# The row scaling of the last 24 pairs of edge tiles on GpSimd, in a graph attention kernel

## The chip, the cores and the metric

One core of a Trainium2 chip runs the whole program. The metric is the device time of one execution in microseconds, the median of several runs. The engines are named as in the profile: PE (TensorE, with PEld for its weight loads), DVE (VectorE), ACT (ScalarE), POOL (GpSimd) and SP (SyncE, which here only issues DMAs). All five work through their own instruction queue in order and meet at semaphores.

## The reference

A graph network of two attention layers is followed by a block with softmax slices; both add to a residual. What matters here is the edge stage of an attention layer. There are 6,250 nodes and 106,250 edges, sorted by destination, 4 heads of 64 features:

```python
e = jax.nn.leaky_relu(el[src] + er[dst], NEG_SLOPE)
ex = jnp.exp(e - segment_max(e, dst)[dst])
a = ex / segment_sum(ex, dst)[dst]
out = segment_sum(a[:, :, None] * feat[src], dst)
out = relu(out + bias)
```

So each edge fetches the feature row of its source, multiplies it with its own weight `a` (one number a head), and the products are summed by destination.

## The kernel before

The program runs in order: constants and weights, an encoder, the edge stage of layer 1, the edge stage of layer 2 (both are the function `edges`), and the slice stage `slice_block`. Each is a block that all engines enter and leave together.

In `edges` the edges lie in 832 tiles of 128. 32 tiles are a batch, so there are NB = 26 batches, and two neighbouring tiles are a pair (the code says duo), 16 pairs in a batch. Each engine has its own loop over batches; the first and the last two batches are written out, so that their number is known when the program is built, the others run in a hardware loop.

For each tile POOL issues an indirect DMA (L858) that gathers 128 table rows (256 features and 8 scores) into `rows[q]`, q being the parity of the batch. It waits, four tiles at a time, until the batch two before has been scaled (`scaled_ready`), as that frees the buffer; so it runs about a batch and a half ahead.

For each batch the weights are prepared while the batch before is summed. ACT picks the scores when the whole batch has been gathered (`pick`, L1168). Then a chain of small steps passes between PE and DVE: scores turned, maxima and sums scanned, carried over tiles by small matmuls, a reciprocal (L1034), the weights (L1038), which PE turns (L1277) into `wt[q]`, a part of a PSUM bank. Last come the `fades`, which ACT copies to SBUF (`copy_fades`, L1178); that releases the next batch's first scaling on DVE. The steps stand in each engine's instructions at fixed places between the tiles: the table at the end of `prep` gives the place, for instance 13 for the addition on DVE, after tile 13's turn.

For each pair, DVE does four things in this order, one pair ahead of PE:

- `make_window` (L1051), 128x256: which edge belongs to which of the 128 nodes from the tile's first on. It compares `iota`, in PSUM, with `rel`, in SBUF;
- `fix` of a tile (L1065), two instructions of one column each: joins the sum of a node that crosses from one tile into the next. It waits for the ACT copy of that tile and for its own predecessor (`fixed`);
- `scale` (L1055), 128x512: `rows` times `wt`, into one of four held buffers `scaled`. It raises `scaled_ready`, on which PE waits (L1293);
- `fix` of the pair's other tile.

PE then multiplies `scaled` with `window` for each tile of the pair (L1297, shown as eight matmuls a pair) into one of four PSUM banks `p_part`, and ACT copies 127 of the 128 columns into `acc` (L1192). PE takes a bank again when its tile has been copied and fixed. Every 8 tiles ACT, and every 4 pairs DVE, load the next tiles' node numbers into registers (`bases`).

After the last fix the block ends, and the slice stage begins with ACT's relu (L1491).

Of the kernel before, what the change touches and what calls it, by code (L numbers as in the profile page):

```python
# [5 lines left out]
ALU = mybir.AluOpType  # L6
# [8 lines left out]
P = 128  # L15
# [11 lines left out]
PAIRS = NB // 2  # L27
DUOS = TPB // 2
DUOS_HELD = 4
EPP = EP // P  # L30
ROW = D + 2 * HEADS
NW = NT * P + P
# [21 lines left out]
def sems(nc, ctx, *names):  # L54
    return [ctx.enter_context(nc.semaphore(n)) for n in names]


def known_below(j, n):

    return isinstance(j, int) and j < n  # L60


def a_tile(j):
# [630 lines left out]
def edges(c, layer):  # L694
# [8 lines left out]
    with ExitStack() as ctx:  # L703
# [3 lines left out]
        def two(name, shape, dt=F32):  # L707
            return [sb(f"{name}{i}", shape, dt) for i in range(2)]
# [48 lines left out]
        moved, row_in, scanned = sems(nc, ctx, *(f"{n}_{layer}" for n in ("er_moved", "row_in", "scanned")))  # L757
        gathered = sems(nc, ctx, *(f"gathered{i}_{layer}" for i in range(2)))
        loaded = sems(nc, ctx, *(f"batch_in{i}_{layer}" for i in range(2)))

        HELD_FE = 6
        if layer == 1:
# [30 lines left out]
        def by_pe(b, name):  # L793
            return b * len(PE_PREP) + PE_PREP.index(name) + 1
# [4 lines left out]
        def slot(q, p):  # L799
            return (q * DUOS + p) % DUOS_HELD  # L800

        HELD = 2 * DUOS_HELD

        with nc.Block(no_gpsimd_drain=True) as block:
            @block.sync
# [39 lines left out]
            @block.gpsimd  # L845
            def _(pool):
                nc.gpsimd.indirect_dma_start(
                    out=first_row[:], out_offset=None, in_=d[f"table{layer}"],
                    in_offset=bass.IndirectOffsetOnAxis(ap=c.first_id[:], axis=0)).then_inc(row_in, 16)
                with pool.Fori(0, PAIRS) as k:  # L850
                    for q in range(2):
                        b = 2 * k + q
                        pool.wait_ge(idx_ready, b + 1)
                        for s in range(TPB):
                            if s % 4 == 0:
                                pool.wait_ge(scaled_ready, b * DUOS + s // 2 + 2)
                            pool.nop(nofuse=True)
                            nc.gpsimd.indirect_dma_start(  # L858
                                out=rows[q][:, s, :], out_offset=None, in_=d[f"table{layer}"],
                                in_offset=bass.IndirectOffsetOnAxis(ap=idx_now[q][:, s:s + 1], axis=0)  # L860
                            ).then_inc(gathered[q], 16)
                if layer == 1:
                    pool.wait_ge(start_ready, 1)
                    for j in range(NT):
                        n = TAIL if j == NT - 1 else P
                        pool.wait_ge(fe_ready, j + 1)
                        pool.nop(nofuse=True)
                        nc.gpsimd.indirect_dma_start(
                            out=d["er_start2"], out_offset=bass.IndirectOffsetOnAxis(ap=start_i[0:n, j:j + 1], axis=0),
                            in_=fe[j % HELD_FE][0:n, D + HEADS:ROW], in_offset=None).then_inc(scattered[j % HELD_FE], 16)  # L870
                    for r in range(HELD_FE):
                        pool.wait_ge(scattered[r], 16 * len(range(r, NT, HELD_FE)))

            @block.vector
            def _(dve):
# [172 lines left out]

                def make_window(k, q, p, by):
                    dve.wait_ge(mm_done, 2 * k + 2)  # L1050
                    V.tensor_tensor(window[:, slot(q, p)], iota[by].unsqueeze(1).broadcast_to([P, 2, P]),  # L1051
                                    c.rel[:, bass.ds(2 * k, 2)].unsqueeze(2).broadcast_to([P, 2, P]), ALU.is_equal)

                def scale(q, p):
# [19 lines left out]
                def batch(b, q, ahead, more=False):  # L1074
                    steps = prep(b + 1, 1 - q) if ahead else {}
                    if more:
                        dve.wait_ge(gathered[q], (b + 2 - q) * 8 * TPB)
                        index(b + 2, q)
                    for p in range(DUOS):
                        k = b * DUOS + p  # L1080
                        old = 2 * k - 2
                        if p == 0:
                            if not known_below(b, 1):
                                at = bases(old, 2)
                        elif p % 4 == 1:
                            at = bases(old, 8 if p + 4 <= DUOS else 2 * (DUOS - p))
                        to = (q, p + 1) if p + 1 < DUOS else (1 - q, 0)
                        of = (q, 2 * p - 2) if p > 0 else (1 - q, TPB - 2)
                        scales = ahead or p + 1 < DUOS
                        fixes = p > 0 or not known_below(b, 1)  # L1090
                        u = 2 * ((p - 1) % 4) if p > 0 else 0
                        if scales:
                            make_window(k + 1, *to, q)
                        if fixes:
                            fix(old, *of, at[u])
                        for step in steps.get(2 * p, ()):
                            step()
                        if scales:
                            if p + 1 == DUOS:
                                dve.wait_ge(prep_by_act, by_act(b + 1, "fades"))  # L1100
                            scale(*to)
                        if fixes:
                            fix(old + 1, of[0], of[1] + 1, at[u + 1])
                        for step in steps.get(2 * p + 1, ()):
                            step()
                        if layer == 1 and not ahead:
                            for j in FEATURES_AT.get(2 * p - 2, []) + FEATURES_AT.get(2 * p - 1, []):
                                features(j)
                    if not ahead:
                        at = bases(ET - 2, 2)  # L1110
                        fix(ET - 2, q, TPB - 2, at[0])
                        fix(ET - 1, q, TPB - 1, at[1])
                        if layer == 1:
                            for t in range(TPB - 2, TPB + 1):
                                for j in FEATURES_AT[t]:
                                    features(j)
# [37 lines left out]
            def _(act):  # L1154
# [10 lines left out]
                def prep(b, q):  # L1165
# [9 lines left out]

                    def copy_fades():
                        act.wait_ge(prep_by_pe, by_pe(b, "fades"))
                        A(fades[q][:].rearrange("p a t -> p (a t)"), p_fade,  # L1178
                          ACT.Copy).then_inc(prep_by_act, 1)
                    return {12: pick, 19: probs, 29: copy_fades}  # L1180
# [34 lines left out]
            def _(pe):  # L1215
# [71 lines left out]
                def batch(b, q, ahead):  # L1287
                    steps = prep(b + 1, 1 - q) if ahead else {}
                    for s in range(TPB):
                        i = b * TPB + s  # L1290
                        if s % 2 == 0:
                            pe.wait_ge(scaled_ready, b * DUOS + s // 2 + 1 + 2 * DUOS)
                        pe.wait_ge(copied, i + 1)  # L1293
                        pe.wait_ge(fixed, i + 1)
                        at = slot(q, s // 2)
# [709 lines left out]
```

## Time and profile before

| | us |
|---|---|
| median of 3 runs (lowest to highest) | 3064.25 (3058.41 to 3065.03) |
| profiled execution, its own time | 3063.06 |
| its span, first to last instruction | 3060.9 |
| PE busy | 2188.7 |
| DVE busy | 2168.1 |
| POOL busy | 1874.1 |
| ACT busy | 1033.2 |

The edge stage of layer 2 runs from about 1614 us to 2711 us of the span. In the timelines below a row gives start, duration, engine, line, operation and how many such instructions were merged; in brackets stands how long the engine had been idle before it, and what ended that. Instructions of DVE and ACT overlap by a little: the next often starts before the last has quite ended, so work is best counted from start to start.

### The profile page before, as it was taken

What the parts mean: (1) busy time and instruction counts of PE and PEld (TensorE: products, weight loads), DVE (VectorE), ACT (ScalarE), POOL (GpSimd) and SP (SyncE); (2) the same over time, 40 slices, a digit from 0 to 9 for tenths busy, and PEclk for the clock granted to TensorE, in tenths of its full rate; (3) what the DMA queues carried; (4) which work ended last, traced back from release to release, by engine and by line L of the source; (5) the groups of instructions that cost most, each with busy time, mean ns of one, the idle gap of its engine ahead of it and who ended that gap; (6) DMA issues with size and microseconds to landing.
All of it is one profiled execution on the core that took longest, in us unless ns stands there. A gap on an engine that the chain in (4) does not pass through costs nothing. (4 is left out here: it accounts for less than half of the span.)

```text
span 3060.9 us, 59315 instructions
## 1 busy us (share of the span) xinstructions
PE 2188.7 (72%) x10990; PEld 1793.5 (59%) x10990; DVE 2168.1 (71%) x8175; ACT 1033.2 (34%) x2722; POOL 1874.1 (61%) x1982
## 2 busy tenths in 40 slices
PE   7999991566666666666683566666766666679999
PEld 4666661455556555556572455565665555556668
DVE  6777764677778777777764677777777777777742
ACT  3555550233333333333330233333333333344420
POOL 1222226777777777777657777777777777514433
PEclk9999995777777777777795777777777777789989
DMA  4111114444444444444325444444444444312204
GB/s 145 45 45 45 45 39 139 112 112 113 112 111 112 112 113 112 112 112 112 91 89 151 113 112 112 112 112 111 113 112 112 112 113 112 85 56 66 62 29 141
DMA packets 167522, 303.35 MB, mean 99 GB/s; under 512 B 44371, under 2 KB 110165, under 8 KB 166790
## 3 DMA queue, kind: packets, MB, share of 16 engines
q0 software_dynamic: 84864, 228.80, 28.2%
q1 hardware_dynamic: 80278, 71.66, 7.6%
q14 instruction: 192, 1.57, 0.2%
q10 hardware_dynamic: 2160, 0.86, 0.1%
q8 instruction: 28, 0.46, 0.1%
HBM read 268.07 MB, written 33.08 MB: 98 GB/s over the span
## 5 line engine op out<-in xcount | busy, mean ns | idle before, releaser
L858 POOL DMA_INDIRECT rows<-table,idx_now x1664 | 1580.6, 950 | 506.9 <-issue 480.7
L1297 PE MATMUL p_part<-window,scaled 128*128 128x128 f32 x6656 | 1237.6, 351 | 221.6 <-DVE scaled L1055 139.5
L1297 PEld LDWEIGHTS p_part<-window,scaled 128*128 128x128 f32 x6656 | 1109.1, 254 | 311.8 <-ACT acc L1192 161.2
L1192 ACT ACTIVATE acc<-p_part 128x254 f32 x1664 | 637.2, 383 | 1232.7 <-PE p_part L1297 1140.7
L1055 DVE TENSOR_TENSOR scaled<-rows,p_w 128x512 f32<-128x512 f32 x832 | 565.4, 680 | 58.4 <-ACT fades L1178 58.4
L1065 DVE SCALAR_TENSOR_TENSOR acc<-acc,fades,p_part 128x1 f32 x3328 | 556.0, 208 | 32.9 <-ACT acc L1192 25.1
L1051 DVE TENSOR_TENSOR window<-p_w,rel 128x256 f32<-128x256 f32 x832 | 349.1, 420 | 125.2 <-PE p_part L1297 71.5
L459 POOL DMA_INDIRECT er_start<-fe,start_i x49 | 48.9, 999 | 308.0 <-DVE fe L544 308.0
L1248 PE MATMUL p_e<-ident,el 128*128 128x128 f32 x52 | 20.5, 394 | 283.8 <-ACT el L1168 283.8
L942 DVE TENSOR_TENSOR e<-p_e,er_now 128x128 f32<-128x128 f32 x52 | 15.2, 292 | 252.5 <-PE p_e L1248 252.5
L633 PE MATMUL p_z<-w1a,xnT 128*128 128x512 f32 x392 | 186.6, 598 | 0.5 <-ACT xnT L579 0.5
L650 PE MATMUL p_fe<-fused,yT 128*128 128x264 f32 x784 | 182.6, 386 | 2.5 <-ACT yT L594 2.5
L1248 PEld LDWEIGHTS p_e<-ident,el 128*128 128x128 f32 x52 | 8.7, 167 | 293.8 <-issue 293.8
L594 ACT ACTIVATE yT<-p_zT,ln_b,ln_g 128x128 f32<-128x128 f32 x392 | 147.4, 465 | 52.1 <-PE p_zT L642 52.1
L650 PEld LDWEIGHTS p_fe<-fused,yT 128*128 128x128 f32 x784 | 145.1, 190 | 25.4 <-ACT yT L594 2.8
L1476 POOL TENSOR_TENSOR low<-logit,top 128x512 f32<-128x512 f32 x49 | 51.1, 1042 | 168.4 <-DVE top L1438 168.4
L1277 PE MATMUL p_w<-ident,weight 128*128 128x128 f32 x52 | 18.9, 364 | 145.0 <-DVE weight L1038 145.0
L1168 ACT ACTIVATE el<-rows 128x128 f32<-128x128 f32 x52 | 16.1, 309 | 301.9 <-DMA rows<-table,idx_now 301.7
L633 PEld LDWEIGHTS p_z<-w1a,xnT 128*128 128x128 f32 x392 | 71.4, 192 | 66.7 <-issue 64.4
L1277 PEld LDWEIGHTS p_w<-ident,weight 128*128 128x128 f32 x52 | 8.2, 158 | 154.4 <-issue 154.4
L1564 PE MATMUL p_sum<-xm,sw 128*128 128x258 f32 (+1 forms) x392 | 94.3, 384 | 3.9 <-POOL sw L1468 3.9
L1556 PE MATMUL bank<-wc,x2T 128*128 128x512 f32 x196 | 94.5, 605 | 0.6 <-ACT x2T L1506 0.5
(298 smaller groups left out, 2509.4 us busy)
## 6 DMA issues: line engine op xcount, KB each, us to landing
rows<-table,idx_now POOLq DMA_INDIRECT x1664
table<-fe SPq DMA_DIRECT2D x49, 132.0 KB, 1.8
table<-fe_next SPq DMA_DIRECT2D x49, 132.0 KB, 1.9
x_rows<-xm SPq DMA_DIRECT2D x49, 128.0 KB, 1.7
x<-x_rows SPq DMA_DIRECT2D x49, 128.0 KB, 2.2
x<-in_x SPq DMA_DIRECT2D x48, 128.0 KB, 2.1
jx<-in_x SPq DMA_DIRECT2D x48, 128.0 KB, 2.2
out<-y SPq DMA_DIRECT2D x48, 128.0 KB, 1.7
```

Source lines behind the costliest of these rows:

```text
L594: a = A(yT[q][:, k * P:(k + 1) * P], p_zT[:, h, i * P:(i + 1) * P], ACT.Relu, bias=c.ln_b[:, k:k + 1], scale=c.ln_g[:, k:k + 1])
L633: M(p_z[q][:, h, :], xnT[q][:, k * P:(k + 1) * P], c.w1a[:, k, cols], start=k == 0, stop=False)
L650: m = M(p_fe[:, 0:ROW], yT[q][:, k * P:(k + 1) * P], c.fused[:, k, :], start=k == 0, stop=k == 7)
L858: nc.gpsimd.indirect_dma_start(out=rows[q][:, s, :], out_offset=None, in_=d[f"table{layer}"], in_offset=bass.IndirectOffsetOnAxis(ap=idx_n ...
L1051: V.tensor_tensor(window[:, slot(q, p)], iota[by].unsqueeze(1).broadcast_to([P, 2, P]), c.rel[:, bass.ds(2 * k, 2)].unsqueeze(2).broadcast ...
L1055: V.tensor_tensor(scaled[:, slot(q, p)].rearrange("p u (h f) -> p u h f", h=HEADS), rows[q][:, 2 * p:2 * p + 2, 0:D].rearrange("p u (h f) ...
L1065: o = V.scalar_tensor_tensor(out=col, in0=col, scalar=fades[q][:, a, s:s + 1], in1=p_part[s % RING][:, a * P:a * P + 1], op0=ALU.mult, op1 ...
L1192: A(c.acc[:, :, bass.ds(at[s % 8] + 1, P - 1)], p_part[s % RING][:, 0:2 * P].rearrange("p (a n) -> p a n", a=2)[:, :, 1:P], ACT.Copy).then ...
L1297: m = M(p_part[s % RING][:, a * P:(a + 1) * P], scaled[:, at, s % 2, a * P:(a + 1) * P], window[:, at, s % 2, :], start=True, stop=True)
L1476: nc.gpsimd.tensor_tensor(low[q][:], logit[q][:], wide(top[q][:]), ALU.subtract).then_inc(low_ready, 1)
L1556: m = M(p_l[:], x2T[j % 2][:, k, :], c.wc[:, k, :], start=k == 0, stop=k == 1)
L1564: m = M(p_sum[s][:, 0:D + 2], sw[q][0:n, s * P:(s + 1) * P], xm[0:n, j % XM, :], start=j == 0, stop=j == NT - 1)
```

## The change

In layer 2 the scaling of pairs 8 to 15 of the last batch but one (NB-2), and of all 16 pairs of the last batch (NB-1), is taken out of DVE's instructions and put behind the last gather in POOL's. POOL can't read PSUM, so in every batch of layer 2 ACT first copies the turned weights from PSUM to a new SBUF tile `wt_kept`, ahead of its copy of the fades. For the 24 pairs DVE's window raises `scaled_ready`, and PE waits for POOL's own semaphore too. Everything else on DVE is as before, its wait for the last batch's fades among it.

```diff
+        if layer == 2:
+            (pool_scaled,) = sems(nc, ctx, "pool_scaled")
+            wt_kept = two("wt_kept", [P, BP])
+        def by_pool(b, p):
+            if layer == 1:
+                return False
+            return known(b, NB - 2) and p >= POOL_FROM or known(b, NB - 1)
+        def pool_scales(b, p):
+            return p - POOL_FROM + 1 + (DUOS if known(b, NB - 1) else 0)
...
+                if layer == 2:
+                    for b in (NB - 2, NB - 1):
+                        q = b % 2
+                        for p in range(DUOS):
+                            if not by_pool(b, p):
+                                continue
+                            pool.wait_ge(prep_by_act, by_act(b, "fades"))
+                            pool.wait_ge(mm_done, 2 * (b * DUOS + p) + 2)
+                            nc.gpsimd.tensor_tensor(
+                                scaled[:, slot(q, p)].rearrange("p u (h f) -> p u h f", h=HEADS),
+                                rows[q][:, 2 * p:2 * p + 2, 0:D].rearrange("p u (h f) -> p u h f", h=HEADS),
+                                wt_kept[q][:, 2 * HEADS * p:2 * HEADS * (p + 1)].rearrange("p (u h) -> p u h", h=HEADS).unsqueeze(
+                                    3).broadcast_to([P, 2, HEADS, HID]), ALU.mult).then_inc(pool_scaled, 1)
...
                         if scales:
-                            make_window(k + 1, *to, q)
+                            w = make_window(k + 1, *to, q)
+                            if by_pool(next_b, next_p):
+                                w.then_inc(scaled_ready, 1)
...
                             if p + 1 == DUOS:
                                 dve.wait_ge(prep_by_act, by_act(b + 1, "fades"))
-                            scale(*to)
+                            if not by_pool(next_b, next_p):
+                                scale(*to)
...
                         act.wait_ge(prep_by_pe, by_pe(b, "fades"))
+                        if layer == 2:
+                            A(wt_kept[q][:], wt[q], ACT.Copy)
                         A(fades[q][:].rearrange("p a t -> p (a t)"), p_fade,
                           ACT.Copy).then_inc(prep_by_act, 1)
...
                             pe.wait_ge(scaled_ready, b * DUOS + s // 2 + 1 + 2 * DUOS)
+                            if by_pool(b, s // 2):
+                                pe.wait_ge(pool_scaled, pool_scales(b, s // 2))
```

## Rows read from the trace of the kernel before

**Rows 1.** Stretches: bounds, length, busy us of PE, PEld, DVE, ACT, POOL; clock, DMA.
```profile
2600.00:2640.00 40.00, 27.20 (x142) 24.02 (x142) 30.17 (x126) 12.95 (x36) 30.25 (x33) 0.74 0.41 109
2662.85:2674.30 11.45, 9.57 (x41) 8.64 (x41) 9.85 (x43) 4.00 (x12) 0.00 (x0) 0.50 0.00 0
2674.30:2684.44 10.14, 6.71 (x41) 6.16 (x42) 8.43 (x34) 3.18 (x9) 0.00 (x0) 0.84 0.00 1
2684.44:2711.02 26.58, 19.45 (x134) 16.40 (x132) 24.34 (x101) 13.03 (x35) 0.00 (x0) 0.98 0.00 1
```

**Rows 2.** The page's groups by cost: the gathers of both layers, with their idle time.
```profile
L858 POOL DMA_INDIRECT rows<-table,idx_now x1664 | 1580.6, 950 | 506.9 <-issue 480.7
```

**Rows 3.** Timeline: the last gather, and ACT's pick of the last batch's scores.
```profile
2658.77 0.95 POOL L858 DMA_INDIRECT rows<-table,idx_now  x1 [0.30 <-issue]
2662.85 0.31 ACT L1168 ACTIVATE el<-rows 128x128 f32<-128x128 f32 x1 [6.72 <-DMA rows<-table,idx_now]
```

**Rows 4.** Waits from 2656 to 2712 us: who for whom, total us, times, longest.
```profile
PE p_part L1297 <- DVE scaled L1055: 5.5, 15, 0.7
```

**Rows 5.** Timeline of the last batch: one pair's work, and a window behind a register load.
```profile
2689.93 0.42 DVE L1051 TENSOR_TENSOR window<-p_w,rel 128x256 f32<-128x256 f32 x1
2690.27 0.33 DVE L1065 SCALAR_TENSOR_TENSOR acc<-acc,fades,p_part 128x1 f32 x2
2690.52 0.68 DVE L1055 TENSOR_TENSOR scaled<-rows,p_w 128x512 f32<-128x512 f32 x1
...
2691.12 0.34 DVE L1065 SCALAR_TENSOR_TENSOR acc<-acc,fades,p_part 128x1 f32 x2
2691.22 0.38 ACT L1192 ACTIVATE acc<-p_part 128x254 f32 x1 [0.18 <-ACT acc L1192]
...
2691.25 1.16 PE L1297 MATMUL p_part<-window,scaled 128*128 128x128 f32 x8 [0.28 <-DVE scaled L1055]
2691.37 0.42 DVE L1051 TENSOR_TENSOR window<-p_w,rel 128x256 f32<-128x256 f32 x1
...
2692.55 0.33 DVE L1065 SCALAR_TENSOR_TENSOR acc<-acc,fades,p_part 128x1 f32 x2
...
2693.03 0.43 DVE L1051 TENSOR_TENSOR window<-p_w,rel 128x256 f32<-128x256 f32 x1
```

**Rows 6.** Timeline of the weights' preparation for the last batch.
```profile
2669.63 4.63 PE L1297 MATMUL p_part<-window,scaled 128*128 128x128 f32 x20
...
2676.22 0.67 DVE L1055 TENSOR_TENSOR scaled<-rows,p_w 128x512 f32<-128x512 f32 x1
...
2679.09 0.68 DVE L1055 TENSOR_TENSOR scaled<-rows,p_w 128x512 f32<-128x512 f32 x1
...
2684.22 0.22 ACT L1178 ACTIVATE fades<-p_carry 128x64 f32<-128x64 f32 x1
```

**Rows 7.** Timeline of DVE's last fixes: the last but two, and the last.
```profile
2709.22 0.35 DVE L1065 SCALAR_TENSOR_TENSOR acc<-acc,fades,p_part 128x1 f32 x2 [0.20 <-DVE acc L1065]
...
2710.67 0.35 DVE L1065 SCALAR_TENSOR_TENSOR acc<-acc,fades,p_part 128x1 f32 x2 [0.20 <-DVE acc L1065]
```

**Rows 8.** Timeline of POOL in the slice stage, its first three instructions there.
```profile
2729.78 1.04 POOL L1476 TENSOR_TENSOR low<-logit,top 128x512 f32<-128x512 f32 x1 [70.07 <-DVE top L1438]
2733.05 1.04 POOL L1476 TENSOR_TENSOR low<-logit,top 128x512 f32<-128x512 f32 x1 [2.23 <-DVE top L1438]
2734.20 1.04 POOL L1468 TENSOR_TENSOR sw<-ex,sscale 128x512 f32<-128x512 f32 x1
```

**Rows 9.** Two lines of the slice stage: shortest, median and longest instruction in ns.
```profile
L1417 DVE TENSOR_TENSOR xm<-bank,jx x49: 409/411/426, 2713.9 to 2906.4; 128x256 f32<-128x256 f32 x49
L1695 POOL TENSOR_TENSOR xb<-x,b_out x49: 720/723/727, 2949.5 to 3053.2; 128x256 f32<-128x256 f32 x49
```

**Rows 10.** Timeline of ACT: a copy of 128x128 that reads PSUM, with the one before.
```profile
2672.11 0.28 ACT L1173 ACTIVATE alpha<-full_max,carry 128x1 f32<-128x1 f32 x1
2672.30 0.27 ACT L1174 ACTIVATE p_e<-down 128x128 f32<-128x128 f32 x1
```

More of the change, by code:

```diff
@@ L29 @@
 DUOS_HELD = 4
+POOL_FROM = 8
 EPP = EP // P
@@ L60, in known_below, with known @@
     return isinstance(j, int) and j < n
+def known(j, n):
+    return isinstance(j, int) and j == n
 def a_tile(j):
@@ L1050, in make_window @@
                     dve.wait_ge(mm_done, 2 * k + 2)
-                    V.tensor_tensor(window[:, slot(q, p)], iota[by].unsqueeze(1).broadcast_to([P, 2, P]),
+                    return V.tensor_tensor(window[:, slot(q, p)], iota[by].unsqueeze(1).broadcast_to([P, 2, P]),
                                     c.rel[:, bass.ds(2 * k, 2)].unsqueeze(2).broadcast_to([P, 2, P]), ALU.is_equal)
@@ L1091, in batch @@
                         u = 2 * ((p - 1) % 4) if p > 0 else 0
+                        next_b, next_p = (b, p + 1) if p + 1 < DUOS else (b + 1, 0)
                         if scales:
-                            make_window(k + 1, *to, q)
+                            w = make_window(k + 1, *to, q)
+                            if by_pool(next_b, next_p):
+                                w.then_inc(scaled_ready, 1)
                         if fixes:
```

## The prediction, made before the changed kernel ran

> **What bounds the kernel now.** I read the stretches first, then POOL's costliest group, then the timeline of the end of the edge stage. The stretches [rows 1] show two regimes. Up to the last gather POOL is the bound: one gather takes 0.95 us and the next follows 0.30 us later [rows 2, 3], so a batch of 32 takes 40.0 us, and in such a stretch DVE is busy for 30.2 of 40 us [rows 1]. All of layer 2 but its end goes at that pace; nothing that DVE saves there would show. The last gather ends at 2659.72 and its rows have landed when ACT picks the scores at 2662.85, after a wait of 6.72 us [rows 3]. From there POOL does nothing [rows 1]. At that moment DVE has just scaled pair 7 of batch NB-2, as it stands still at the addition that follows tile 13's place. So the change's 24 pairs are all that is left, and 48.2 us of stage (2662.85 to 2711.02) without a gather.
>
> These 48 us split at the last batch's fades, which end at 2684.44 [rows 6]. In the first part (21.6 us) the last batch's weights are prepared beside pairs 8 to 15; PE runs at the granted clock 0.50 (1.2 GHz) up to 2674.3 and at 0.84 on average behind it [rows 1]. In the second part (26.6 us, clock 0.98, so 2.4 GHz nearly throughout) only the pair loop runs, and DVE is busy for 24.3 of 26.6 us [rows 1]. The waits say the same: PE waits for `scaled`, 15 times [rows 4]. DVE bounds the loop: window to fix 0.34 us, fix to scale 0.25, scale to fix 0.60, fix to window 0.25, together 1.44, and 0.23 more where node numbers are loaded [rows 5].
>
> **The change part by part: the second part, 16 pairs.** Removed from DVE are 16 scales of 0.60 us from start to start [rows 5]. They don't give 9.6 us, as two other limits lie close below.
>
> First DVE itself. A fix waits for its predecessor's end; two that follow each other directly start 0.35 + 0.20 = 0.55 us apart [rows 7]. So far the scale filled that gap. Without it a pair takes 0.34 + 0.55 + 0.25 = 1.14 us: of each 0.60, 0.30 is left as gain.
>
> Second POOL. A multiplication of 128x512 there takes 1.04 us, and two in a row start 1.15 us apart (2733.05 and 2734.20), that with two semaphore waits each, as the new ones have [rows 8]. Third ACT: a tile takes 0.38 + 0.18 = 0.56 us [rows 5], a pair 1.13. PE is busy 1.16 us a pair [rows 5], partly pipeline. So four engines end up between 1.13 and 1.16 us a pair where 1.44 was, and the register loads decide which is last.
>
> Count from the fades' end, F. POOL: first scale from F + 0.1 to F + 1.15, so PE starts pair 0 about 0.45 later than DVE's 0.69 us scaling let it, and pair 15 at F + 1.15 + 15 x 1.15 = F + 18.4. DVE: window 1 starts about F + 0.3; its 14 steps to window 15 take 14 x 1.14 = 16.0, three register loads of 0.23 and one of 0.46 (the fourth, read as its neighbours) 1.15, and about 0.55 is lost at the start to copies that POOL's pace delays: window 15 at F + 18.0, and PE could start at F + 18.45. The two agree. From window 15 on DVE has 0.34, three fixes 0.55 apart, then from 2709.22 on what it has now, 1.45 us to the start of the last fix and 0.35 for that [rows 7]: 0.34 + 1.65 + 1.45 + 0.35 = 3.8. End at F + 21.8, where it is F + 26.58 now [rows 1]: **4.8 us gained**.
>
> **The first part, up to the fades.** Eight scales, 4.8 us of DVE, go to POOL, which stands free at 2659.72 and can do pairs 8, 9 and 10 while everybody waits for the rows to land. They take 3 x 1.15 = 3.5 us, and the wait lasts 3.1, until 2662.85 [rows 3]; later ones follow when their buffer is free, each well ahead of its tile. But F hangs on the chain of small steps between DVE and PE, and there most of the 4.8 doesn't count. Pair 8's scale stands between the scans and the maxima that PE waits for: 0.6. Pairs 9 to 12 fall beside PE's block of 20 matmuls, 4.63 us at clock 0.50 [rows 6]; the chain's next matmuls are queued behind that block, and DVE's fixes wait for its copies: nothing. Pairs 13 and 14 [rows 6] stand in series ahead of the reciprocal and the weights: 1.2. Pair 15 and pair 0 come after the chain's last DVE step: nothing. **1.8 us gained.**
>
> Added there: ACT copies 128x128 weights out of PSUM before the fades. The nearest row, the exponential of the same shape from PSUM to PSUM, takes 0.27 us and starts 0.19 after the instruction ahead of it [rows 10]; I take 0.2, with 0.1 and 0.3 as ends. It delays F, so **0.2 is lost**; DVE's last fix of batch NB-2 and POOL's first scale queue behind it. In the other 25 batches the same copy is hidden: DVE has about 10 us of slack a batch under the gathers [rows 1], and the gathers don't feel it either: when a batch's first gather goes out, it waits for pair 1 of the batch two before, of which pair 7 is scaled by then. The price without that cover would be 25 x 0.2 = 5 us.
>
> **Sum.** 4.8 + 1.8 - 0.2 = 6.4 us. Against the profiled execution: 3063.06 - 6.4 = 3056.7. Its time is 1.2 below the median of the runs, so 3064.25 - 6.4 = 3057.8. What follows, the slice stage, moves forward by the same amount.
>
> **What the trace doesn't show, bounded.** (a) POOL's multiplication reads `rows` with a gap between the two tiles of a pair. At the low end it costs what two rows of its size show, 1.04; at the high end it is two pieces of 256, each as dear as the 0.72 of that size [rows 9], 1.45 and 1.55 from start to start. That would cost 15 x 0.40 = 6 us and leave a gain of 0.4. I take 1.04: same size, same broadcast operand. (b) PE's extra wait: nothing if it fits in the 0.28 us that PE idles a pair [rows 5], else some 0.05 (PE starts 0.05 after the scale's end there) on 16 pairs, 0.8. I take nothing. (c) Leaving the gather loop: POOL's first multiplication may come 0.1 or 0.3 us after the gather [rows 3]; nothing either way, since PE takes pair 8 only after 2666. (d) PE's clock: if the shorter pause before the weights keeps it at 2.4 GHz, or the chain is not held by PE, up to the other 3 us of the first part come free; if the clock is at 1.2 GHz for three more pairs of the last batch, each costs about 0.9 (2.05 against 1.15), 2.7.
>
> The multiplication itself costs 1.04 us on POOL where DVE takes 0.68 [rows 5, 8], 1.53 times as much. The Trainium skill, GPSIMD Engine Reference, section "Engine selection", advises against elementwise two-input work on GpSimd, as it is about 2 times slower there; worked out by that, an estimate, a scale would take 1.36 us, a pair 1.47, and the gain would shrink from 6.4 to 1.6 us. By the row of the same size it is not so dear.
>
> **The rivals.**
>
> *POOL is dearer than its rows, or the four engines hinder each other.* With limits at 1.13 to 1.16 us each little delay shows. At 1.3 us a pair (halfway between 1.15 and 1.44) 2.3 us go, at the 1.55 of (a) 6. Gain 0.4 to 4: 3060.3 to 3063.9, within 0.2%. For it: no row shows four engines so close together. Against: four buffers and four banks lie between them. Chance 0.22.
>
> *The first part gives more*, by (d): gain 8 to 9.5, 3055 to 3056. Chance 0.10.
>
> *Slower: DVE and POOL block each other.* POOL would multiply for 90% of the last 20 us, DVE would read and write SBUF beside it all the time. If each scale took twice as long, 2.2 us from start to start, pair 15 would start 15 x 1.05 = 15.7 us later: 3064.25 - 6.4 + 15.7 = 3073.6. The point from which it decides is a pair period of about 1.6 us. Against it: in the slice stage POOL's 49 additions and DVE's 49 residual additions vary by 7 and 17 ns [rows 9], though the latter read SBUF and PSUM like the window does and run both beside POOL and alone. The Trainium skill, GPSIMD Engine Reference, section "Specifications", has the two engines share SBUF interfaces, with contention against DVE instructions that have two SBUF inputs or use both ports; by that rule the loop's window, with one input in PSUM, stays clear of it, and the constant durations agree. Chance 0.05.
>
> *It does nothing*: the scales leave DVE, but something else sets the pace at today's 1.44 us, or the end of the block waits for a queue that I don't see. 3064.25. Chance 0.05.
>
> **How the numbers follow.** The forecast, a gain of 5 to 8 us, has 0.58. 0.2%, or 6.1 us, is about what a measurement can tell from no change, and the sum is just above it; so of the 0.58 I give 0.42 to a gain over 6.1 and 0.16 to one below. With the 0.10 of the second rival that makes faster 0.52; same 0.16 + 0.22 + 0.05 = 0.43; slower 0.05. The range: below, the largest gain (9.5) from the median, 3054.8, and some 3 more, as half the spread of the three runs (3058.41 to 3065.03) is 3.3: 3051.8. Above, a gain of 2 from the median, 3062.3, which leaves out the dearest POOL and the slower case.
>
> **What would show it.** POOL: 24 multiplications of 1.04 us, three of them before 2663.3, the last 16 at 1.15 apart. The fades end about 1.6 us earlier, at 2682.8. In the last batch windows 1.15 to 1.2 us apart instead of 1.44; two fixes 0.55 apart. The last fix ends near 2704.6. Unchanged: the gathers at 1.25, ACT's pick at 2662.85, the slice stage's length. Wrong it would be if POOL's row were longer than 1.2, if DVE's window or fix grew beside it, or if the chain to the fades were shortened by much more or less than 1.8.

## The result, and the profile after

Over 13 runs of each kernel the median went from 3061.97 us to 3056.74, **5.2 us less**: the ratio is 0.9982, interval 0.9973 to 0.9990. The forecast was 6.4 us less. The gain is clear of noise, as the interval excludes 1, but at 0.18% it lies just under the 0.2% at which the forecast had put the limit of a clear change, on the side that had got 0.43.

The profiled execution took 3051.38 us with a span of 3049.6, against 3060.9 before, so 11.3 us less. That is twice what the medians show, and one has to see first where it lies. The pick of the last batch's scores (ACT) opens the first part; the end of the last fades copy, called F, closes it and opens the second; the end of DVE's last fix closes the second part; the slice stage runs from there to the end of the span.

| us | pick | pick to F | F to last fix | last fix to end of span |
|---|---|---|---|---|
| before | 2662.85 | 21.59 | 26.58 | 349.88 |
| after | 2662.22 | 19.48 | 23.22 | 344.68 |
| less | 0.63 | 2.11 | 3.36 | 5.20 |

The page of the kernel after, its groups by cost: DVE's scales (L1087) are 808 where 832 windows stand, so 24 are gone, and the gathers answer to [rows 2].
```profile
L877 POOL DMA_INDIRECT rows<-table,idx_now x1664 | 1579.5, 949 | 506.9 <-issue 477.9
L1087 DVE TENSOR_TENSOR scaled<-rows,p_w 128x512 f32<-128x512 f32 x808 | 549.9, 681 | 59.4 <-ACT fades L1216 59.4
L1083 DVE TENSOR_TENSOR window<-p_w,rel 128x256 f32<-128x256 f32 x832 | 349.9, 421 | 126.1 <-PE p_part L1337 70.0
```
The stretches after, the two parts (PE, PEld, DVE, ACT, POOL busy with their counts, then the granted clock, DMA share and GB/s), and the first part again in two pieces:
```profile
2662.22:2681.70 19.48, 14.69 (x86) 13.22 (x86) 14.30 (x68) 7.36 (x23) 5.21 (x5) 0.77 0.00 1
2681.70:2704.92 23.22, 18.60 (x129) 16.53 (x128) 16.24 (x85) 12.96 (x34) 16.22 (x16) 1.00 0.01 1
...
2662.22:2672.70 10.48, 8.81 (x41) 7.98 (x41) 7.48 (x38) 4.12 (x13) 3.86 (x4) 0.57 0.00 0
2672.70:2681.70 9.00, 5.87 (x45) 5.24 (x45) 6.82 (x32) 3.23 (x11) 1.35 (x2) 1.00 0.01 3
```
Beside the stretches of before [rows 1], the second part has DVE down from 24.34 to 16.24 us busy, POOL up from nothing to 16.22, and no engine busy throughout: the loop is now held by waits between engines and by something that isn't counted as busy.

POOL's timeline from the last gather on, and the waits from 2656 to 2705 us (who for whom, total us, times, longest):
```profile
2658.14 0.95 POOL L877 DMA_INDIRECT rows<-table,idx_now  x1 [0.30 <-issue]
2659.10 3.05 POOL L889 TENSOR_TENSOR scaled<-rows,wt_kept 128x512 f32<-128x512 f32 x3
2664.99 1.04 POOL L889 TENSOR_TENSOR scaled<-rows,wt_kept 128x512 f32<-128x512 f32 x1 [2.85 <-PE p_part L1337]
...
2681.77 12.05 POOL L889 TENSOR_TENSOR scaled<-rows,wt_kept 128x512 f32<-128x512 f32 x12 [6.48 <-ACT fades L1216]
2694.12 2.17 POOL L889 TENSOR_TENSOR scaled<-rows,wt_kept 128x512 f32<-128x512 f32 x2 [0.29 <-PE p_part L1337]
```
```profile
POOL scaled L889 <- PE p_part L1337: 8.9, 7, 2.8
...
DVE window L1083 <- PE p_part L1337: 3.2, 6, 0.7
DVE acc L1097 <- DVE acc L1097: 3.0, 15, 0.2
```
Three multiplications stand before the pick, as forecast. But twelve in a row take 12.05 us, 1.00 from start to start, not 1.15, and at 2694 POOL stands and waits for PE to free a buffer. POOL is ahead; it is not what the loop waits for. In place of PE's waits for `scaled` [rows 4] stand DVE's waits for its own last fix, 15 of 0.2 us, and its windows' waits "for PE".

DVE's timeline after tells what those windows really wait for: two pairs without a load of node numbers, then one with.
```profile
2686.24 0.35 DVE L1097 SCALAR_TENSOR_TENSOR acc<-acc,fades,p_part 128x1 f32 x2 [0.20 <-DVE acc L1097]
2686.51 0.42 DVE L1083 TENSOR_TENSOR window<-p_w,rel 128x256 f32<-128x256 f32 x1
2686.84 0.33 DVE L1097 SCALAR_TENSOR_TENSOR acc<-acc,fades,p_part 128x1 f32 x2
2687.38 0.35 DVE L1097 SCALAR_TENSOR_TENSOR acc<-acc,fades,p_part 128x1 f32 x2 [0.20 <-DVE acc L1097]
2687.64 0.42 DVE L1083 TENSOR_TENSOR window<-p_w,rel 128x256 f32<-128x256 f32 x1
2687.98 0.33 DVE L1097 SCALAR_TENSOR_TENSOR acc<-acc,fades,p_part 128x1 f32 x2
2688.51 0.35 DVE L1097 SCALAR_TENSOR_TENSOR acc<-acc,fades,p_part 128x1 f32 x2 [0.20 <-DVE acc L1097]
2689.31 0.42 DVE L1083 TENSOR_TENSOR window<-p_w,rel 128x256 f32<-128x256 f32 x1 [0.45 <-PE p_part L1337]
...
2698.99 0.35 DVE L1097 SCALAR_TENSOR_TENSOR acc<-acc,fades,p_part 128x1 f32 x2 [0.20 <-DVE acc L1097]
2700.02 0.42 DVE L1083 TENSOR_TENSOR window<-p_w,rel 128x256 f32<-128x256 f32 x1 [0.68 <-PE p_part L1337]
```
A plain pair is 1.13 us from window to window (2686.51 to 2687.64), with the two fixes 0.53 to 0.54 apart: that step of the prediction held. But where node numbers are read, the window comes 0.80 us after the second fix (2688.51 to 2689.31) instead of 0.27, and the last time 1.03 (2698.99 to 2700.02). That is 0.53 more three times and 0.76 once, **2.35 us**, where the prediction had put 1.15. PE, which the wait names, had freed those buffers some pairs earlier; what stands at these places in the program is the register load.

### The profile page after: what moved, and what is told of

It is laid out like the page before. It is cut to its first block and busy times, and to the rows that moved or that the text cites. A ratio compares the mean times of both kernels' runs of the same rounds, so it can differ in the third digit from the quotient of the medians.

```text
span 3049.6 us, 59389 instructions
## 1 busy us (share of the span) xinstructions
PE 2189.2 (72%) x10990; PEld 1795.5 (59%) x10990; DVE 2155.2 (71%) x8151; ACT 1039.0 (34%) x2748; POOL 1897.6 (62%) x2006
## 5 line engine op out<-in xcount | busy, mean ns | idle before, releaser
L1087 DVE TENSOR_TENSOR scaled<-rows,p_w 128x512 f32<-128x512 f32 x808 | 549.9, 681 | 59.4 <-ACT fades L1216 59.4
L1516 POOL TENSOR_TENSOR low<-logit,top 128x512 f32<-128x512 f32 x49 | 51.1, 1042 | 122.3 <-DVE top L1478 122.3
```

The lines of the kernel that those rows point to most:

```text
L1087: V.tensor_tensor(scaled[:, slot(q, p)].rearrange("p u (h f) -> p u h f", h=HEADS), rows[q][:, 2 * p:2 * p + 2, 0:D].rearrange("p u (h f) ...
```

## The experiments

Each diff is against the changed kernel. None of these kernels changes what is computed. All their stretches stand in one table. The runs come from several chips, on which the kernel before took from 3061.4 to 3068.2 us, so the times are compared by the ratio to the kernel before on the same chip, where there is one. The clock is the mean granted clock from pick to F.

| kernel | pick to F | clock | F to last fix | last fix to end | median or single us | ratio |
|---|---|---|---|---|---|---|
| before | 21.59 | 0.66 | 26.58 | 349.88 | 3061.97 | 1 |
| before_again | 20.84 | 0.75 | 26.59 | 349.88 | 3069.72 | |
| after | 19.48 | 0.77 | 23.22 | 344.68 | 3056.74 | 0.9982 |
| after_again | 19.44 | 0.77 | 23.21 | 344.50 | 3055.51 | 0.9984 |
| after_third | 21.77 | 0.50 | 23.23 | 349.02 | 3056.54 | 0.9978 |
| last_only | 22.32 | 0.65 | 23.22 | 345.92 | 3057.81 | |
| eight_only | 19.48 | 0.77 | 26.25 | 344.98 | 3054.52 | |
| copies_only | 22.22 | 0.66 | 26.58 | 347.96 | 3062.66 | 0.9999 |
| pool_slower | 21.78 | 0.50 | 23.21 | 348.82 | 3058.28 | |
| pool_slowest | 21.77 | 0.50 | 23.96 | 344.35 | 3057.31 | |
| window_two_sbuf | 20.96 | 0.66 | 26.45 | 347.05 | 3058.30 | |
| loads_early | 20.53 | 0.67 | 22.49 | 349.57 | 3057.41 | 0.9987 |
| loads_stall32 | 21.16 | 0.66 | 21.14 | 349.29 | 3061.31 | 0.9977 |
| loads_stall_again | 19.62 | 0.77 | 21.14 | 349.21 | 3054.21 | 0.9971 |

How far a column can be trusted shows in the repeats. From F to the last fix, kernels that agree in it agree to 0.02 us (after three times, last_only, pool_slower), so a tenth there is an effect. From pick to F the changed kernel alone gives 19.44 to 21.77, and the clock goes with it: those that carry its first part have 21.77 or 21.78 at 0.50, 20.53 to 21.16 at 0.66 or 0.67, and 19.44 to 19.62 at 0.77. A like mean doesn't make a like course either, as the clock can be low at another place. The slice stage, which no experiment touches, gives 344.35 to 349.88. So the second part is read from profiles, the first part step by step with the clock beside it, and whole kernels from timed runs.

**Each half alone: last_only** scales only the last batch's 16 pairs on POOL, **eight_only** only the eight pairs of the batch before it, **copies_only** none, so that the weights' copies stand alone.
```diff
-            return known(b, NB - 2) and p >= POOL_FROM or known(b, NB - 1)
+            return known(b, NB - 1)                              # last_only
+            return known(b, NB - 2) and p >= POOL_FROM           # eight_only
+            return False                                         # copies_only
...
```


> GpSimd scales the 16 pairs of the last batch alone; pairs 8 to 15 of the batch before go back to VectorE. If the two parts of the change add up (theory A): from ACT's last pick to the end of the last batch's fades as before plus the copy, 21.6 + 0.2 = 21.8 us; from there to the last fix as in the changed kernel, 23.2 us; 45.0 together, against 48.2 before and 42.7 changed. If GpSimd's head start in the batch before matters to the last batch (theory B), the second part is longer than 23.7 us.

> GpSimd scales pairs 8 to 15 of the last batch but one alone. Theory A: pick to fades 19.5 us as in the changed kernel, fades to last fix 26.6 us as before; 46.1 together. If the earlier fades are not due to the eight scales but to TensorE's clock in that one execution (theory B), pick to fades is 20.2 or more: 21.6 before, less the 1.6 that was forecast net.

> ACT's copies of the weights stay in all 26 batches, GpSimd scales nothing. Theory A: the copies are hidden under the gathers in all but the last batch; pick to fades 21.8 us, fades to last fix 26.6, whole time within 0.1% of before. Theory B: every batch pays its 0.15 to 0.2 us: 4 to 5 us slower, gathers further apart than 1.25 us on the mean of a batch.

last_only has the whole gain of the second part, 23.22, and eight_only the first part of the changed kernel, 19.48, with 26.25 behind it; that is 0.33 below before, as a pause of 0.3 us that stands there in before (below) is missing from this stretch. Each gain stands in its own stretch. copies_only gave 3062.66 us against 3064.04, ratio 0.9999, interval 0.9990 to 1.0009: the copies cost nothing that can be measured, so the cover that the prediction named in the other 25 batches holds. Its profile has 22.22 from pick to F, 0.63 above before, more than the 0.2 forecast for the copy, and its rows tell why:
```profile
2681.79 1.07 PE L1337 MATMUL p_part<-window,scaled 128*128 128x128 f32 x4
2684.97 0.27 ACT L1215 ACTIVATE wt_kept<-p_w 128x128 f32<-128x128 f32 x1
2685.13 0.23 ACT L1216 ACTIVATE fades<-p_carry 128x64 f32<-128x64 f32 x1
```
The fades start 0.16 after the copy, near the 0.2 forecast. The four matmuls ahead of those that make the fades took 1.07 us here, at a clock of 0.54, and 0.67 in the execution of before, at 0.96: most of the 0.63 is the clock and not the copy.

**Is POOL a limit?** A memset ahead of each scale of the last batch makes POOL's pair 1.14 us long (128 elements wide) or 1.36 (384).
```diff
+            pad = sb("pad", [P, DUOS, 128])                      # pool_slowest: 384
...
+                                if known(b, NB - 1):
+                                    nc.gpsimd.memset(pad[:, p, :], 0.0)
```


> As the changed kernel, with one more instruction of GpSimd ahead of each of the last batch's 16 scales (a memset of 128x128, about 0.2 us). Theory A: GpSimd has slack in the last batch, VectorE's fixes and loads of node numbers set the pace; fades to last fix 23.2 to 23.9 us. Theory B: GpSimd sets the pace, and 16 x 0.2 to 0.3 us show: 26.4 to 28 us.

> As the changed kernel, with a memset of 128x384 (about 0.4 us) ahead of each of the last batch's scales on GpSimd; the memset of a third of that size changed nothing (23.21 us from the fades to the last fix). Theory A (GpSimd decides once a pair takes it longer than VectorE's 1.2 us): 1.04 + 0.4 = 1.35 to 1.45 us a pair, 16 of them and 4 us to the last fix: 25.3 to 27 us. If GpSimd's pace doesn't reach the end at all (theory B): 23.2 again.

With 1.14 us a pair, the period that the prediction had taken, the second part is 23.21, unchanged. With 1.36 it is 23.96, 0.74 longer. POOL's instructions then follow each other without a pause, so it sets the pace:
```profile
2705.89 0.42 POOL L889 MEMSET pad<- 128x384 f32 x1
2706.27 1.04 POOL L892 TENSOR_TENSOR scaled<-rows,wt_kept 128x512 f32<-128x512 f32 x1
2707.25 0.42 POOL L889 MEMSET pad<- 128x384 f32 x1
2707.63 1.04 POOL L892 TENSOR_TENSOR scaled<-rows,wt_kept 128x512 f32<-128x512 f32 x1
```
The first multiplication starts 0.08 us behind F, the last one 15 x 1.36 = 20.4 later; with its own 1.04 and the 2.48 from its end (2708.67) to that of the last fix (2711.15) this makes 24.0. By the same sum POOL would reach 23.2 at (23.2 - 0.08 - 1.04 - 2.48) / 15 = 1.31 us a pair, an estimate from these rows. In the changed kernel it takes 1.00. 23.96 lies between the two expectations, which had counted a longer tail, and the first rival, POOL dearer than its rows, is refuted: 24 multiplications took 1041 to 1055 ns.

**Can DVE and POOL block each other?** In the last two batches of layer 2 the window reads its row of numbers from SBUF instead of PSUM, so that both its inputs lie in SBUF.
```diff
-                    return V.tensor_tensor(window[:, slot(q, p)], iota[by].unsqueeze(1)...
+                    return V.tensor_tensor(window[:, slot(q, p)], (c.iota[:] if late else iota[by]).unsqueeze(1)...
```


> As the changed kernel, but the windows that are made in the last two batches read the node numbers' ramp from SBUF in place of PSUM, so that VectorE's window has two inputs in SBUF beside GpSimd's multiplications. Theory A (the two engines share SBUF interfaces for such instructions): windows or multiplications that overlap take longer than their 0.42 and 1.04 us, windows in stretches without a multiplication stay at 0.42; fades to last fix above 24 us. Theory B (no contention on this chip's traffic): 0.42 and 1.04 everywhere and 23.2 us as in the changed kernel.

Times of one line: shortest, median and longest in ns, first and last start; the first row is the 15 windows behind F, the second POOL's multiplications.
```profile
L1083 DVE TENSOR_TENSOR window<-iota,rel x15: 420/469/1111, 2683.9 to 2705.7; 128x256 f32<-128x256 f32 x15
L889 POOL TENSOR_TENSOR scaled<-rows,wt_kept x24: 1036/1042/1257, 2659.1 to 2701.7; 128x512 f32<-128x512 f32 x24
```
And the same two lines of the kernel after:
```profile
L1083 DVE TENSOR_TENSOR window<-p_w,rel x15: 417/419/425, 2682.6 to 2701.2; 128x256 f32<-128x256 f32 x15
L889 POOL TENSOR_TENSOR scaled<-rows,wt_kept x24: 1041/1042/1055, 2659.1 to 2698.1; 128x512 f32<-128x512 f32 x24
```
With the operand in PSUM the window takes 417 to 425 ns beside POOL; with both in SBUF the twelve windows that met a multiplication took 0.47 to 1.11 us, the three that met none 0.42. A multiplication took up to 1257 ns instead of 1055, and twelve in a row 13.51 us instead of 12.05. The second part is 26.45, within 0.13 of before: the gain of the last batch is gone. The slower rival is a real mechanism, and it is the operand in PSUM that keeps this loop's windows out of it. The Trainium skill, GPSIMD Engine Reference, section "Specifications", says that GpSimd's SBUF interfaces are shared with VectorE and contended by instructions with two SBUF inputs; the trace agrees, and gives the price here: 3.2 us on 16 pairs.

One small instruction of the changed kernel was longer beside POOL too. In the preparation of the last batch DVE multiplies `is_tile` with `alpha`, both in SBUF (L1033, L1001 before). Its rows in before, in after and in after_third, with POOL's multiplication beside it:
```profile
2674.02 0.24 DVE L1001 TENSOR_SCALAR tile_ends<-is_tile,alpha 128x32 f32<-128x32 f32 x1
...
2671.97 1.04 POOL L889 TENSOR_TENSOR scaled<-rows,wt_kept 128x512 f32<-128x512 f32 x1 [0.30 <-PE p_part L1337]
2672.69 0.36 DVE L1033 TENSOR_SCALAR tile_ends<-is_tile,alpha 128x32 f32<-128x32 f32 x1
...
2674.09 1.04 POOL L889 TENSOR_TENSOR scaled<-rows,wt_kept 128x512 f32<-128x512 f32 x1 [0.67 <-PE p_part L1337]
2674.44 0.72 DVE L1033 TENSOR_SCALAR tile_ends<-is_tile,alpha 128x32 f32<-128x32 f32 x1
```
In the four profiles whose POOL is idle there it takes 0.23 or 0.24 us. In the ten in which POOL multiplies it takes 0.32 to 0.72 and ends 0.03 to 0.04 behind the end of the multiplication, every time. (In earlier batches, beside the gathers, it reached 0.49 in before as well.) That it waits for POOL here is read from these ends; no run moved it out of the way.

**The register loads.** Two edits move them. loads_early reads the next node numbers between the two fixes of the pair before. loads_stall32 reads all 32 of the last batch while DVE stands still in the preparation of that batch (6.6 us at the addition behind PE in the kernel after).
```diff
                         if early and (p % 4 == 0 or p + 1 == DUOS):          # loads_early
+                            at_next = bases(old + 2, min(8, 2 * (DUOS - p - 1)) or 2)
...
                         if layer == 2 and known(b, NB - 2) and p == 6:       # loads_stall32
+                            for i in range(0, KEPT, 8):
+                                kept.extend(bases((NB - 1) * TPB + i, 8))
...
```


> As the changed kernel, but in the last batch VectorE loads the node numbers of the next four pairs between the two fixes of a pair, where it waits for its own predecessor anyway, and not behind the second fix. Theory A (VectorE's loads in the open cost 0.53 us three times and 0.76 once): windows 1.13 us apart throughout, fades to last fix 20.8 to 21.6 us against 23.2, whole time 1.5 to 2.4 us below the changed kernel. Theory B (ACT, at 0.56 us a tile, is the pace): less than 0.5 us gained.

> The changed kernel once more, for a second trace beside the others. The same edge stage: pick to fades 19.5 us, fades to last fix 23.2 us. The slice stage was 5.2 us shorter in its first trace than in that of before, on the same instructions: if that is a difference between executions (theory A), it comes out anywhere from 344 to 350 us here and in the other runs; if the change causes it (theory B), 344.7 here and about 350 where GpSimd scales nothing.

> As the changed kernel, but VectorE loads all 32 node numbers of the last batch into registers in its pause of 6.6 us before the last addition that waits for gathered rows, and none in the last batch. Theory A (the loads are the term that the forecast took too small, 0.53 us three times, 0.76 once, and one more before the last two fixes): windows 1.13 to 1.14 us apart throughout, fades to last fix 20.6 to 21.4 us against 23.2, with ACT at 0.56 us a tile as the next limit. Theory B (the loads only fill a pause that something else ends): 22.5 us as with the loads between the fixes. The whole time follows by 1.8 to 2.6 us, if TensorE's clock in the first part is the same.

loads_early gave 22.49, 0.72 less than after_again on the same chip (23.21), between the two expectations. Its timeline shows why moving the load is not hiding it:
```profile
2689.36 0.33 DVE L1097 SCALAR_TENSOR_TENSOR acc<-acc,fades,p_part 128x1 f32 x2
2690.28 0.35 DVE L1097 SCALAR_TENSOR_TENSOR acc<-acc,fades,p_part 128x1 f32 x2 [0.58 <-DVE acc L1097]
2690.54 0.42 DVE L1083 TENSOR_TENSOR window<-p_w,rel 128x256 f32<-128x256 f32 x1
```
The window now follows after 0.26, but the second fix comes 0.92 after the first instead of 0.53: of the 0.53 that the load costs in the open, 0.39 are left. Only some of the 0.20 us for which that fix waited anyway covers it.

loads_stall32 takes 21.14 from F to the last fix, **2.1 less**. At the four places of the 2.35 us the window now comes 0.26 or 0.27 behind the second fix; the first two rows show the second of them, where the changed kernel has 0.80. Now another engine is often the last one, ACT, whose tiles follow back to back, 0.56 apart:
```profile
2696.97 0.35 DVE L1098 SCALAR_TENSOR_TENSOR acc<-acc,fades,p_part 128x1 f32 x2 [0.20 <-ACT acc L1238]
2697.23 0.42 DVE L1084 TENSOR_TENSOR window<-p_w,rel 128x256 f32<-128x256 f32 x1
...
2703.82 0.38 ACT L1238 ACTIVATE acc<-p_part 128x254 f32 x1 [0.18 <-ACT acc L1238]
2704.38 0.38 ACT L1238 ACTIVATE acc<-p_part 128x254 f32 x1 [0.18 <-ACT acc L1238]
2704.94 0.38 ACT L1238 ACTIVATE acc<-p_part 128x254 f32 x1 [0.18 <-ACT acc L1238]
```
Thirty-two of those are 17.9 us, and DVE's fixes at the end of that run wait for ACT. The 2.1 is thus not the 2.35 alone: 0.34 of it is the tail, where one more load is gone, a pause of 0.35 (below) has moved ahead of F, and about 1.0, the remainder of the sum, is lost to ACT.

**Once more, on other chips:** the kernel before, loads_stall32 and the changed kernel again.

> The kernel before once more, for a second trace. If the first part of the tail (pick to fades) varies with TensorE's clock from execution to execution (theory A): 21 to 23 us, with the second part at 26.6 us as before, and a slice stage anywhere from 344 to 350 us. If the stretches are fixed by the kernel (theory B): 21.6, 26.6 and 349.9 us again.

> The kernel with VectorE's 32 node numbers loaded in its pause once more, beside the changed kernel on the same chip. Theory A: fades to last fix 21.1 us, and the whole time about 2 us (0.07%) below the changed kernel's. Theory B: what the last batch gains is lost in the first part, as the loads don't fit in the pause: no gain in the whole time.

> The changed kernel beside it on the same chip: 23.2 us from the fades to the last fix, 0.998 of the time before.

before_again repeats 26.59 and 349.88, but has 20.84 from pick to F at clock 0.75, where before had 21.59 at 0.66. loads_stall_again repeats 21.14, and its ratio is 0.9971, interval 0.9961 to 0.9982 (3054.21 us against 3063.53), after 0.9977, 0.9968 to 0.9986, on the other chip. The changed kernel, timed beside it, got 3056.54 and 0.9978, 0.9969 to 0.9987. So reading the node numbers in the pause has the lowest ratio of all: its 2.1 us stand in both traces of the second part, and the medians on this chip show 2.3, though their intervals overlap, so for the whole kernel it isn't proven. (3061.31 in the table is no slower kernel but a slower chip: the kernel before took 3068.15 there.) In the changed kernel's own third profile the first part ran like this (its two pieces):
```profile
2663.98:2674.48 10.50, 9.26 (x41) 8.62 (x41) 7.51 (x38) 3.99 (x12) 3.52 (x4) 0.50 0.00 0
2674.48:2685.75 11.27, 10.04 (x44) 8.95 (x44) 7.16 (x32) 3.34 (x10) 1.69 (x2) 0.50 0.01 2
```
Against the two pieces of the kernel after above, the instructions are the same, PE's level is 1.2 GHz throughout, where after has risen to 2.4 by the second piece, and that piece takes 11.27 instead of 9.00.

## Why the prediction was right or wrong

**The second part: right in its mechanism, short in one term, with a pause left out.** Forecast 4.8 us gained, F + 21.8; measured 3.36, F + 23.22. What held: 24 scales of 1.04 us on POOL, 0.30 us saved on a plain pair instead of the 0.60 removed, because two fixes in a row stand 0.53 apart where the forecast had 0.55, a plain pair at 1.13 where it had 1.14, and the tail behind the last window, 3.76 us (2701.16 to 2704.92) where it had 3.8. The step that failed is "three register loads of 0.23 and one of 0.46 ... 1.15": they took 2.35. The 0.23 was read from a loop in which the scale stood behind the window's fix [rows 5]. The change removed that scale, so each load now stands in the open at 0.53, the last at 0.76. That the loads are the term is shown by loads_stall32, and that they are dearer without the scale by eight_only, the same kernel with the last batch's scales back on DVE:
```profile
2683.60 0.34 DVE L1097 SCALAR_TENSOR_TENSOR acc<-acc,fades,p_part 128x1 f32 x2
2684.08 0.42 DVE L1083 TENSOR_TENSOR window<-p_w,rel 128x256 f32<-128x256 f32 x1
```
There the window comes 0.48 us behind the second fix, and 0.71 the last time; every kernel that scales the last batch on POOL and leaves the loads in place has about 0.80 and 1.03. How the scale covers them stays argued.

Of the 1.42 us missed, 1.20 are the loads. A further 0.35 stood between the two instructions of one fix (2692.44 and 2692.93, idle "issue"). The trace of before has the same pause, of 0.3 us, which the forecast had put at nothing:
```profile
2694.80 0.21 DVE L1065 SCALAR_TENSOR_TENSOR acc<-acc,fades,p_part 128x1 f32 x1
2695.24 0.22 DVE L1065 SCALAR_TENSOR_TENSOR acc<-acc,fades,p_part 128x1 f32 x1 [0.23 <-issue]
```
Its cause stays open. The 14 plain steps give back 0.13. One term had its size by luck: window 1 comes at F + 0.87, where the forecast had 0.3 and 0.55 for late copies. The idle time ahead of it is "issue", 0.39 us (2682.57), at the load of the first two node numbers, and it is as long in loads_stall32 (0.73 from fix to window), where POOL waits for no buffer. So by its place this is a fifth load, which before showed at 0.06 and which now stands in the open at 0.5.

The loads' price was read from rows of before and given no bounds, as if the change left it alone. What hid it was the very scale that the change takes away.

**POOL as a co-limit: wrong, without consequence.** The forecast had POOL's chain and DVE's agree at F + 18.4. POOL runs at 1.00 us a pair, not at the 1.15 that the pair of rows in the slice stage showed [rows 8], where the two multiplications were different instructions. As DVE's chain gave about the same number, the sum hid the error; pool_slower shows that POOL at 1.14 isn't felt. The Trainium skill, GPSIMD Engine Reference, section "Engine selection", puts such work at about 2 times DVE's time on GpSimd; here it is 1042 ns against 681, 1.53 times, and the measurement decides. Its advice as such would have cost the gain of this part, since what counted was not which engine is quicker but which one the loop waits for.

**The first part: two of three terms right, one short, and a wait that was not in it.** Forecast 1.8 for the eight scales less 0.2 for the copy; measured 2.11 in the two profiles, but with different courses of the clock. The way there can be cut at two matmuls of PE: the one on `tile_ends`, and the turn of the weights.

| us (mean clock from pick to F) | pick to `tile_ends` on PE | from there to the turn | turn to F |
|---|---|---|---|
| before, before_again, copies_only, last_only (0.65 to 0.75) | 11.55 to 11.56 | 6.94 to 6.96 | 2.32 to 3.82 |
| after, after_again, eight_only (0.77) | 10.93 to 10.97 | 5.90 to 5.91 | 2.60 to 2.61 |
| loads_early (0.67) | 11.33 | 5.91 | 3.29 |
| after_third, pool_slower, pool_slowest (0.50) | 11.33 to 11.34 | 6.51 to 6.52 | 3.92 to 3.93 |

Up to the turn the four profiles without the eight scales on POOL agree to 0.02 us, so this is read well. Pair 8's 0.6 is there: DVE reaches its instruction on `is_tile` and `alpha` 0.71 us earlier than before, but that instruction then takes longer beside POOL, and 0.6 is left, or 0.2 where it takes 0.72. Pairs 13 and 14 give 1.05 instead of 1.2, and 0.43 where PE stays at 1.2 GHz. The copy costs 0.16 instead of 0.2. So the change brings 1.5 us at the clock of after, 1.1 in loads_early, and 0.5 where the clock stays low; the rest of the 2.11 lies behind the turn, where before alone varies by 0.76 from one execution to the next. Bound (d), PE's clock, did occur, in single executions of either kernel; whether the change shifts how often is not shown.

**The sum.** 3.36 and 0.5 to 1.5 make 3.9 to 4.9 us, and the medians show 5.2, with an interval from 3.1 to 8.3 (0.0010 and 0.0027 of 3062). So the gain is accounted for within its noise. That the median misses the forecast 6.4 by 1.2, just what the loads took too much, shows nothing: the stretches miss it by 1.5 to 2.5.

**The slice stage: "unchanged" failed as a sign, though not as a statement on the change.** It took 349.88 before and 344.68 after. The same two lengths appear with the changed kernel's own code (344.50 and 349.02), so a look at one profile of each would have credited the change with 5 us that it does not make. Two rows, before and after: 33 us of that stage, in both from 236 us behind the last fix.
```profile
2947.00:2980.00 33.00, 30.45 (x181) 24.06 (x182) 10.66 (x30) 6.61 (x16) 5.32 (x8) 0.74 0.16 46
```
```profile
2940.90:2974.00 33.10, 30.93 (x201) 25.31 (x202) 11.56 (x29) 6.52 (x16) 7.06 (x11) 0.90 0.22 69
```
At clock 0.90 PE issues 201 matmuls in the time in which it issued 181 at 0.74. The 0.63 us by which the pick comes earlier lies ahead of the change's first scale, and is variation too.

**The rivals.** POOL dearer: refuted by its rows and by pool_slower. Four engines hindering each other would have cost 2.3 us at a pair of 1.3; a plain pair takes 1.13 and the second part lost 1.42, to another cause. The first part gives more: no, it gave 0.5 to 1.5, and the median of 5.2 lies under the 8 at which this rival starts. The blocking of DVE and POOL: absent in the pair loop, as argued, shown to exist there one operand away, and to judge by its times met once in the preparation, at 0.1 to 0.5 us, which the forecast had not looked for. Does nothing: refuted.

## What to carry to other kernels

When an instruction leaves an engine, ask what it was covering there: register reads, semaphore waits and other things that count as no busy time were measured beside it, and their price must be bounded anew without it. If the engine stands still somewhere earlier, such reads can go there, and that was worth 2.1 us here beside the 3.4 that the moved scales gave. Before work is moved to GpSimd beside VectorE, look where VectorE's inputs lie: one input in PSUM against two in SBUF made the difference between a gain of 3.4 us and 0.1. The look has to include the small instructions on the chain that others wait for.

## What the runs showed of the hardware that was not expected

- GpSimd ran the 128x512 multiplication with a broadcast operand 1.00 us from start to start in a row of twelve, shorter than one instruction's record of 1.04, and the first one followed the last gather within 0.01 us (2658.14 + 0.95 to 2659.10), where the gathers themselves stand 0.30 apart.
- A load of eight node numbers into registers cost DVE 0.53 us in the open, and the last in the loop, of six, 0.76; with a scale ahead of the last fix 0.23 and 0.46. The changed kernel's profile books it as a wait for another engine, whose work was done.
- The contention of DVE and GpSimd is uneven: of twelve windows with two SBUF inputs that met a multiplication, five took 0.47 us against 0.42, the others 0.54 to 1.11.
- A 128x32 instruction of DVE on SBUF took 0.32 to 0.72 us instead of 0.24 and ended 0.03 to 0.04 us behind GpSimd's multiplication, in ten profiles of ten.
- Stretches of one and the same code differ between executions with PE's granted clock, by 2.3 us in 20 (after and after_third) and by 5.5 us in 345, and the clock differs between executions of one kernel.
